# Two sweeps that stop at the last real tile, a gather ring twice as deep, and row numbers moved to make room

### Which function is being tuned?

```python
# layer 0: attention message passing (4 heads of 64), then a small expert FFN
e_ob = sigmoid(s_src[src] + s_dst[dst] + att_b)
ev = exp(e_ob - max(e_ob, axis=0))
attn = ev / segment_sum(ev, src, n)[src]
heads = [segment_sum(attn[:, l:l+1] * h_em[dst], src, n) for l in range(4)]
x = x + concatenate(heads, axis=-1);  x = x + ffn0(layernorm(x))

# layer 1: degree-normalised mean over the edges, a linear layer, then an FFN for half of the nodes
agg = segment_sum(edge_weight[:, None] * layernorm(x)[dst], src, n)
degree = segment_sum(edge_weight, src, n)
x = x + (layernorm(x) + relu((agg / degree[:, None]) @ W.T + b));  x = x + ffn1(layernorm(x))
```

### What does the change do?

The sweeps run to tile 97. The padding tiles get no slots; the last supertile has two tiles, and its twelve dense slices are placed two at a time, so six stand between the visits of each tile. Layer 0's ring grows from 8 to 16 units, with `AHEAD` (the offset of its semaphores) to match. The row numbers that stay in SBUF for layer 0 become bf16 and are freed after it; the four-byte ones go to DRAM in `unpack` and are loaded again at the start of layer 1. Row broadcasts cover two units instead of four. `CS`, the number of slots per partition, goes from 3200 to 3328 by the formula.

```diff
-RINGS = (8, 4)
-MAX_SLOTS = E + MIN_SLOTS * (T - 1)
+RINGS = (16, 4)
+MAX_SLOTS = E + MIN_SLOTS * TR
-ROWS_AT_ONCE = 4
+ROWS_AT_ONCE = 2
-AHEAD = 8
+AHEAD = 16
...
-        self.nrow = sb("nrow", [P, CS])
+        self.nrows = dram("nrows", [P, CS])
...
+            ch.link(dve.memset(nslots[:, TR:T + 1], 0.0))
...
+def tiles_of(s):
+    return TR - s * QUAD if isinstance(s, int) and s == ST - 1 else QUAD
+def slices_at(slices, s, place):
+    n = QUAD // tiles_of(s)
+    return slices[n * place:n * place + n]
 def over_slices(core, eng, layer, visit, tile_end, slices, last_slices):
     def supertile(s, first):
-        for i in range(QUAD):
+        def dense(place):
+            if not first:
+                for piece in slices_at(slices, s, place):
+                    piece(s - 1)
+        for i in range(tiles_of(s)):
...
-            if not first:
-                slices[SLICES * i](s - 1)
+            dense(SLICES * i)
...
-    with eng.Fori(2, ST) as s:
+    with eng.Fori(2, ST - 1) as s:
         supertile(s, False)
-    tile_end(T - 1, QUAD - 1, ST - 1, last_unit(core, eng, layer))
+    supertile(ST - 1, False)
+    tile_end(TR - 1, (TR - 1) % QUAD, ST - 1, last_unit(core, eng, layer))
...
+            sp.dma_start(core.nrows, nrow).then_inc(stored, 16)
...
-            dve.tensor_scalar(core.nrow[:, :], raw[:, :, 0], -1.0, None, ALU.mult).then_inc(planes, 1)
+            dve.tensor_scalar(nrow, raw[:, :, 0], -1.0, None, ALU.mult).then_inc(planes, 1)
...
+            dve.tensor_copy(core.nrow[:, :], nrow).then_inc(planes, 1)
...
-                        load_rows(r * 2 + (k // ROWS_AT_ONCE + 1))
+                        load_rows(r * (RING // ROWS_AT_ONCE) + (k // ROWS_AT_ONCE + 1))
                     if k % ROWS_AT_ONCE == 1:
-                        sp.wait_ge(rows_loaded, r * 32 + (k // ROWS_AT_ONCE + 2) * 16)
+                        sp.wait_ge(rows_loaded, r * (16 * RING // ROWS_AT_ONCE) + (k // ROWS_AT_ONCE + 2) * 16)
...
         loads = [
             (weight[:, :], core.weights),
+            (nrow[:, :], core.nrows),
...
+            core.nrow = core.sb("nrow", [P, CS], BF16)
```

More of the change, by code:

```diff
@@ L682, in supertile @@
                 tile_end(t - 1, (i - 1) % QUAD, s if i else s - 1, lo)
-            if not first:
-                slices[SLICES * i](s - 1)
+            dense(SLICES * i)
             with eng.Fori(lo + 1, early) as u:
                 visit(u, t, i, "inner")
-            if not first:
-                slices[SLICES * i + 1](s - 1)
+            dense(SLICES * i + 1)
             visit(early, t, i, "early")
             visit(early + 1, t, i, "late")
-            if not first:
-                slices[SLICES * i + 2](s - 1)
+            dense(SLICES * i + 2)
             visit(early + 2, t, i, "last")
@@ L718, in unpack @@
         dst = flat(core.rows[:, :, :])[:, CS:2 * CS].bitcast(I32)
+        nrow = flat(core.rows[:, :, :])[:, 2 * CS:3 * CS]
         by_chunk = flat(core.rows[:, :, :])[:, RAW_AT + CS * REC:RAW_AT + CS * REC + CS // 2].bitcast(BF16)
@@ L733, in _ @@
                 .then_inc(stored, 16)
-            sp.wait_ge(stored, 48)
+            sp.wait_ge(stored, 64)
         @block.vector
@@ L742, in _ @@
             dve.wait_ge(planes, 3)
+            dve.tensor_copy(core.nrow[:, :], nrow).then_inc(planes, 1)
+            dve.wait_ge(planes, 4)
         @block.tensor
@@ L750, in _ @@
                 for b in range(lo, hi):
-                    last = nc.tensor.transpose(bank[n % 4][:, (b - lo) * P:(b - lo + 1) * P], core.nrow[:, b * P:(b + 1) * P],
+                    last = nc.tensor.transpose(bank[n % 4][:, (b - lo) * P:(b - lo + 1) * P], nrow[:, b * P:(b + 1) * P],
                                                core.ident_f[:, :])
@@ L1251, in tile_end @@
                 nc.scalar.activation(agg[:, i, :], agg_ps[:, i % 2, 0:MSG0], ACT.Copy).then_inc(agg_copied, 1)
+                if isinstance(t, int) and t == TR - 1:
+                    act.sem_inc(agg_copied, T - TR)
             def load_x(s):
@@ L1381, in layer1 @@
         w_route_bias = core.sb("w_route_bias", [P, 1], ctx=ctx)
+        nrow = core.sb("nrow1", [P, CS], ctx=ctx)
         agg_ps = core.ps(ctx, "agg_ps1", [P, 2, 512])
@@ L1432, in visit @@
                     dve.wait_ge(agg_done, CH * v + (c + 1 - CH) + FAR)
-                    dve.tensor_scalar(onehot[:, c, :], core.niota[:, i % 2, :], core.nrow[:, bass.ds(q * CH + c, 1)],
+                    dve.tensor_scalar(onehot[:, c, :], core.niota[:, i % 2, :], nrow[:, bass.ds(q * CH + c, 1)],
                                       weight[:, bass.ds(q * CH + c, 1)], ALU.is_equal, ALU.mult).then_inc(onehot_ready, 1)
@@ L1680, in supertile, with dense @@
             def supertile(s, first):
-                for i in range(QUAD):
+                def dense(pieces):
+                    if not first:
+                        for piece in pieces:
+                            piece(s - 1)
+                for i in range(tiles_of(s)):
+                    *before, after = [piece for n in range(SLICES) for piece in slices_at(slices, s, SLICES * i + n)]
                     _, early = tile_cuts(core, act, 1, s * QUAD + i)
-                    if not first:
-                        slices[SLICES * i](s - 1)
-                        slices[SLICES * i + 1](s - 1)
+                    dense(before)
                     tile_end(s * QUAD + i, i, s, early + 2)
-                    if not first:
-                        slices[SLICES * i + 2](s - 1)
+                    dense([after])
             supertile(0, True)
             supertile(1, False)
-            with act.Fori(2, ST) as s:
+            with act.Fori(2, ST - 1) as s:
                 supertile(s, False)
+            supertile(ST - 1, False)
+            act.sem_inc(agg_copied, T - TR)
             for piece in slices:
```

### Where does the old version spend its time?

One profiled execution on the slowest core, in us unless ns is written; L12 is line 12 of the kernel. 1 busy time (PEld: TensorE's weight loads), 2 busy tenths in 40 slices (PEclk: granted clock), 3 DMA queues, 4 the chain that ended last, 5 costly groups with the idle time before them and its releaser, 6 DMA issues. The chain is left out here.

```text
span 7295.4 us, 119410 instructions
## 1 busy us (share of the span) xinstructions
PE 4684.2 (64%) x19838; PEld 3169.0 (43%) x19839; DVE 4173.0 (57%) x16115; ACT 934.5 (13%) x2664; POOL 4819.7 (66%) x4839
## 2 busy tenths in 40 slices
PE   0133333333333488888888887875899998998981
PEld 0021221221221355555555555543666666666661
DVE  7755555555555466666666666653544444444434
ACT  0000000000000122222222222220111111111110
POOL 0277777777777577776666767644777777777740
PEclk9999999999999798998898989887999999999995
DMA  1000000000000322222222222253333333333344
GB/s 50 5 9 9 9 9 9 9 8 9 9 9 8 92 58 60 55 56 52 55 59 55 58 52 56 55 46 94 110 113 111 110 109 113 110 110 110 110 75 144
DMA packets 346186, 434.09 MB, mean 60 GB/s; under 512 B 173310, under 2 KB 253572, under 8 KB 345224
## 3 DMA queue, kind: packets, MB, share of 16 engines
q0 software_dynamic: 179968, 271.35, 16.9%
q1 hardware_dynamic: 112268, 107.15, 4.7%
q10 hardware_dynamic: 53628, 52.77, 2.2%
HBM read 376.76 MB, written 54.15 MB: 59 GB/s over the span
## 5 line engine op out<-in xcount | busy, mean ns | idle before, releaser
L634 POOL DMA_INDIRECT ring<-tab,idx x3248 | 3300.2, 1016 | 1284.5 <-issue 957.1
L467 POOL DMA_INDIRECT sorted<-rec,slot_at x1568 | 1502.5, 958 | 848.2 <-issue 537.0
L1133 PE MATMUL agg_ps<-msg,onehot 128*128 x4024 | 1219.4, 451 | 302.3 <-DVE msg L903 256.3
L1433 DVE TENSOR_SCALAR onehot<-niota,nrow,weight 128x128 f32<-128x128 f32 x2012 | 688.3, 366 | 1076.0 <-PE agg_ps L1548 962.0
L1548 PE MATMUL agg_ps<-ring,onehot 128*128 x4024 | 1032.7, 405 | 231.9 <-SPq L1409 175.9
L1133 PEld LDWEIGHTS agg_ps<-msg,onehot 128*128 128x128 f32 x4024 | 811.1, 216 | 553.6 <-issue 438.4
L1548 PEld LDWEIGHTS agg_ps<-ring,onehot 128*128 128x128 f32 x4024 | 777.2, 200 | 482.7 <-issue 375.5
L570 PE MATMUL counts_ps<-onehot,not_before 128*128 128x101 bf16 x1568 | 386.1, 267 | 561.6 <-DVE slot_f L497 561.6
L482 DVE TENSOR_SCALAR onehot<-iota_f,rows 128x101 bf16<-128x101 f32 x1568 | 402.9, 284 | 471.3 <-PE counts_ps L570 375.4
L577 PE MATMUL counts_ps<-onehot,before 128*128 128x101 bf16 x1568 | 384.4, 272 | 300.6 <-DVE onehot L482 300.5
L878 DVE TENSOR_TENSOR onehot<-niota,nrow 128x256 f32<-128x256 f32 x1006 | 423.2, 425 | 193.9 <-PE agg_ps L1133 162.4
(11 more groups left out here) (257 smaller groups left out, 4945.2 us busy)
## 6 DMA issues: line engine op xcount, KB each, us to landing
chunk_rows<-chunk_row_numbers SPq DMA_DIRECT2D x103, 512.0 KB
ring<-tab,idx POOLq DMA_INDIRECT x3248
sorted<-rec,slot_at POOLq DMA_INDIRECT x1568, 2.1
xb<-in_x ACTq DMA_DIRECT2D x25, 512.0 KB
tab<-rows ACTq DMA_DIRECT2D x25, 512.0 KB
base<-x ACTq DMA_DIRECT2D x25, 512.0 KB
base<-base SPq DMA_DIRECT2D x25, 512.0 KB, 4.0
out_rows<-base ACTq DMA_DIRECT2D x25, 512.0 KB, 2.8
```

Of the source, the lines that this page charges most:

```text
L467: nc.gpsimd.indirect_dma_start(core.sorted, bass.IndirectOffsetOnAxis(ap=slot_at[:, s:s + 1], axis=0), rec[:, s, :], None).then_inc(scatte ...
L634: core.nc.gpsimd.indirect_dma_start(ring[:, slot, 0:width], None, table, bass.IndirectOffsetOnAxis(ap=idx[:, slot:slot + 1], axis=0))\
L1133: nc.tensor.matmul(out, onehot[:, c, :], msg[:, bass.ds(q % 2, 1), c, :].rearrange("p a m -> p (a m)"), start=place == "first" and c == 0, ...
L1433: dve.tensor_scalar(onehot[:, c, :], core.niota[:, i % 2, :], core.nrow[:, bass.ds(q * CH + c, 1)], weight[:, bass.ds(q * CH + c, 1)], ALU ...
```

### How fast was the old version?

| What | Value |
|---|---|
| Median of 3 runs | 7316.96 us (7308.76 to 7326.08) |
| Profiled execution | 7297.16 us, span 7295.4 us |
| PE, DVE, POOL, ACT busy in the span | 64%, 57%, 66%, 13% |
| Gathers of both layers (L634) | 3248, 1016 ns each |
| One-hot builds of layer 1 (L1433) | 2012, four per visit, so 503 visits |
| Message multiplies of layer 0 (L903) | 404, 1223 ns each |

### Faster or slower?

Run time went down by 1.1%.

The changed kernel takes 7239.43 us (median, 7205.90 to 7249.48); the kernel before took 7314.91 us beside it. The ratio, taken over all runs and not from the two medians, is 0.9887, with a 95% interval of 0.9852 to 0.9922: faster by 75 us at the medians, where 7254 us had been forecast. The two traces lie only 48 us apart (spans of 7295.4 and 7247.8 us), because the profiled execution of before, at 7297.16 us, was quicker than its timed runs, and that of the changed kernel, at 7249.48 us, the slowest of its four; so totals are taken from the runs, and the traces tell where the time went.

What follows compares the result with a forecast made beforehand. Consumers were taken to bound layer 0, gather issue and TensorE to be near their limit in layer 1. Ring 10 + padding tiles 40 + 28 - row numbers 15 = 63 us, giving 7254 us, between 7205 and 7292.

Steps and rivals of the forecast that it cites:

- Eight units fewer per layer: Ends of both sweeps: dropping the padding tiles' units saves 48 us in layer 0, 40 in layer 1; 40 and 28 net.
- What the denser slices give back: Last supertile: two tiles must hide the dense work of four, taking back 8 us in layer 0, 12 in layer 1.
- A ring of sixteen gathered units: Layer 0 sweep: little more than VectorE's 7.3 us wait for landed units can be regained, about 10 us over the sweep.
- The preparation: Before layers 0 and 1: storing 1.7 MB of row numbers costs 7 us, loading them 8 us, 15 us together.
- Smaller broadcasts and bf16 row numbers: In the sweeps: put at nothing, as a broadcast is issued about three visits before it is needed.
- The way to a slower kernel: Two-unit broadcasts come late, holding VectorE some 0.4 us in each of 395 units, 160 us: about 7410 us; slower given 0.09.

### Why was the prediction right in its sum and wrong in three of its terms?

**The main cause is the end of the sweeps: the two padding tiles are gone from both.** With the tiles alone taken out, ring and row numbers as before, the kernel took 7215.9 us against 7320.9, a ratio of 0.9853 (0.9833 to 0.9873); with the ring, the row numbers and the broadcasts alone it took 7330.8 us, a ratio of 1.0011 (0.9995 to 1.0026). The time, 7239 us, lies 15 us from the 7254 us forecast, within the range of 7205 to 7292. But that it came so near was luck: the sum's errors went both ways.

**Eight units fewer per layer, forecast at 40 and 28 us: right in kind, too small.** The stretch from the end of tile 95 to the last tile fell by 52 us in layer 0 (119.8 to 67.6) and 42 us in layer 1 (99.6 to 57.6), 94 us and not 68. The price of a padding unit was the term that was mis-sized: it was taken from windows in which real tiles are swept, 6.04 and 5 us a unit. But every empty slot was gathered from row 0, so that the 128 reads of a padding gather all went to one row. With the same tiles and units and only those reads spread over the table, the stretches took 100.1 and 81.6 us, and the kernel 7278.5 us instead of 7320.9. So 38 us of the 94 (19.7 and 18.0) were the one row, and the windows of before showed it: 0.92 and 0.95 of the DMA engines' time for 47 and 88 GB/s.

**What the denser slices give back, forecast at 8 and 12 us: too small.** Two tiles must now do a whole supertile's dense work, the work that four tiles did. Without the one row the padding tiles cost 100.1 - 67.6 = 33 us in layer 0 and 81.6 - 57.6 = 24 us in layer 1. Against the 48 and 40 us of eight units that is 16 us given back in each layer; that the dense work is what takes them was not shown by itself. These two errors, 38 us missed and 12 us given back more than assumed, are the 26 us between 68 and 94.

**A ring of sixteen gathered units gives 10 us: wrong in sign.** The reading behind it was right, that the consumers set the pace: GpSimd waited 176.5 us of 1800 before a full ring and now waits 183.3 us for indices, and VectorE's wait for landed units only fell from 7.3 to 1.7 us. The step that failed is that a ring which is not needed costs nothing. On one chip the changed kernel took 7242.0 us and the same kernel with a ring of eight 7217.7 us. The layer 0 sweep from the first tile to tile 95 took 2370 to 2387 us in every trace with sixteen units and 2337 to 2355 us in every trace with eight. The loss stands in TensorE's busy time, at a lower granted clock: the same 8009 matmul records took 1915.0 us at 0.89 with sixteen units and 1893.6 us at 0.90 with eight, 21 of the 24 us between the two sweeps. One and the same piece of a supertile (a group of four tiles) took 21.66 us at a clock of 1.00, all of it at the higher of the two levels (2.4 GHz), and 25.12 us at 0.86, part of it at the lower (1.2 GHz). Of 18 supertiles with equal work 5 to 9 took over 102 us, at 0.87, with sixteen units, against 0 to 3 with eight. How the ring brings that about was not shown, nor whether it is the ring's depth or the larger buffers that come with it. What differs is that GpSimd's waits become fewer and longer (28 of up to 11.8 us instead of 56 of up to 7.4 us); that this shifts the other engines against the clock is only a guess. The clock averaged over the kernel doesn't set the time by itself either: with the tiles alone, executions at 0.932 and 0.934 took 7220 and 7214 us.

Where the padding tiles stayed in, the deeper ring did help at one place: the end of layer 0 took 104.4 us instead of 119.8 in the one trace with ring, row numbers and broadcasts alone. With the padding tiles gone there is nothing of this left to gain: the end takes 67.6 us with a ring of sixteen and 67.3 and 67.6 with one of eight.

The Trainium skill says in "TensorE: Matmul & The Clock Gate", section "Part 1: The HAM clock gate (the "warmup" mystery)", that the point at which the clock changes depends on where the first matmul falls in the chip's own watch, and differs from run to run of one kernel. The traces agree that it differs from run to run: of the same 18 supertiles of the changed kernel, nine ran at 0.87 in one execution and five in another.

**The preparation, 15 us for storing and loading the four-byte row numbers: about right.** The unpacking grew by 5 us (34.2 to 39.1) and the start of layer 1 by 6 us (46.1 to 52.2), 11 us in all; 7 and 8 had been worked out from the bytes. In the time of the kernel it is not seen: with the whole change but a ring of eight the kernel took 7216.3 us, as much as with the tiles alone, 7215.9.

**Smaller broadcasts and bf16 row numbers cost nothing: right.** With both in place and a ring of eight, the sweep to tile 95 took 2343.5 and 2345.6 us, within the 2337 to 2355 us of the kernels that have neither. The way to a slower kernel, broadcasts that come too late and hold VectorE 160 us, did not occur: between 2600 and 4400 us VectorE waited 10.1 us for broadcasts in the changed kernel and 4.6 us before.

By the medians, the tiles alone give 105 us and the ring takes 24 of them; that leaves 81 of the measured 75, and the 6 us between them lie within the spread of the runs. By the two traces, 94 us are gained at the ends, 7 us in layer 1 up to tile 95 and 10 us before the unpacking, and 50 us are lost in layer 0 up to tile 95 and 11 us in preparation: 50 us, where the spans differ by 48. The 10 us are a sort that is done earlier in both traces of the changed kernel (records read at 2366 to 2368 us, in all other kernels at 2377 to 2382); why is open.

### What carries over to other kernels?

Padding that is gathered is not just work without use: look where it reads. A window in which the DMA engines are 90 to 95% busy while the GB/s are no higher than elsewhere (here 47 and 88, against 56 and 113 where the two sweeps run over real tiles) is the sign, and spreading the addresses is worth a try where the padding itself must stay; here it gave 42 us in one line. A deeper buffer helps the side that waits for data, so read which side that is, and measure the deeper ring by itself: here it cost 24 us, and without it, and without the memory rearranged for it, the kernel took 7216 us.

### What did the runs show of the hardware?

While gathers of 128 reads from one row were under way, the DMA engines were 90 to 95% busy at 47 to 88 GB/s; with the same gathers from different rows they were 23 to 39% busy at 51 to 108 GB/s. The pace of layer 0 went with TensorE's granted clock: of supertiles with 342 or 343 matmul records, those at 0.87 took 102.1 to 102.7 us and the others, at 0.88 to 0.93, 96.3 to 101.2. With 8009 matmul records in either, one sweep up to tile 95 took 2345.6 us at 0.90 and another 2369.6 us at 0.89.
